# A six-stage transformer kernel: another queue for the maxima, another order of loads, and fused vector passes

### What does this kernel compute?

```python
x = layernorm(x + attn(x, Wqkv, bqkv, Wout, bout))   # 16 heads of 16, causal softmax
x = layernorm(x + gate(x, ctx, W_k, b_k, gamma, beta))
x = layernorm(x + ffn(x, W_g, W_u, W_d))
# gate:
kv = ctx @ W_k.T + b_k
sim = (x @ kv) @ kv.T * 256 ** -0.5
attn = softmax((sim - mean) * rsqrt(var + 1e-6) * gamma + beta)
# ffn, sign weights:
s = 127 / max(abs(rms_norm(x)))
xq = clip(round(s * rms_norm(x)), -128, 127) / s
out = (silu(xq @ sign(W_g).T) * (xq @ sign(W_u).T)) @ sign(W_d).T
```

### What was edited?

The maxima's transfers (`load_max`) go from SyncE's program to ScalarE's, one step later. The offsets of the early work of the four batches become 0, 3, 15 and 27 steps instead of 0, 3, 6 and 9. The value weights and their bias are loaded ahead of the inputs of batches 2 and 3; the feed-forward weights are loaded after step 10's transfers and the later stages' after step 26's; the signs of the feed-forward weights are taken at steps 30 to 35 instead of 12 to 17. GpSimd adds the output bias to the residual at step 12 of each batch. In the gate, subtract-and-multiply, gamma, beta (two half-tile instructions and two whole ones) become four half-tile instructions. In the rounding, one whole-tile instruction disappears.

```diff
+EARLY = (0, 3, 15, 27)
-            return [(b, s - 3 * b) for b in range(B)]
+            return [(b, s - EARLY[b]) for b in range(B)]
...
@@ sync
-                            if o == 6 * half + 8:
-                                load_max(sub, b, half)
...
-            for b in range(1, B):
-                load(X[:, 2 * b:2 * b + 2, :], x[:, 2 * b:2 * b + 2, :], f"xb{b}")
+            load(X[:, 2:4, :], x[:, 2:4, :], "xb1")
+            load(wqkv[:, :, 2 * D:3 * D], w[:, :, 2 * D:3 * D], "v")
+            load(bv[:, :], t["bv"].partition_broadcast(P), "bv")
             for b in range(2):
                 ones_row(b)
-            stream(0, -6, -1)
-            load(wqkv[:, :, 2 * D:3 * D], w[:, :, 2 * D:3 * D], "v")
-            load(bv[:, :], t["bv"].partition_broadcast(P), "bv")
+            for b in range(2, B):
+                load(X[:, 2 * b:2 * b + 2, :], x[:, 2 * b:2 * b + 2, :], f"xb{b}")
+            stream(0, -6, 0)
             load(cx[:, :], t["ctxT"], "ctx")
-            stream(0, -1, 4)
             load(bout[:, :], t["bout"].partition_broadcast(P), "a0")
...
             load(bet[:, :], t["beta"].partition_broadcast(P), "x1")
+            stream(0, 0, 10)
             load(raw[:, 0, :, :], t["wgT"].rearrange("(c p) n -> p c n", p=P), "f")
...
-            stream(0, 4, 9)
+            stream(0, 10, 26)
             load(pes[:, :, :], t["pe"], "w")
...
-            stream(0, 9, STEPS_END[0])
+            stream(0, 26, STEPS_END[0])
@@ gpsimd
+                    if sub == 0 and o == 12:
+                        if b == 0:
+                            pool.wait_ge(ld["a0"], 64)
+                        full(pool, "xT", 0, b)
+                        xb = X[:, 2 * b:2 * b + 2, :]
+                        pool.tensor_tensor(xb, xb, bout[:, :].unsqueeze(1).broadcast_to([P, 2, D]),
+                                           ALU.add).then_inc(x_biased, 1)
@@ scalar
+            def load_max(sub, b, half):
+
+                result(act, "mT", sub, b, half)
+                for e in range(2):
+                    dst = stk[64 * e + KQ:64 * e + KT, slot(b), 0, 4 * half:4 * half + 4, :].bitcast(F32)
+                    act.dma_start(dst.rearrange("p a (t q) -> p (a t) q", t=2),
+                                 mT[8 * e:8 * e + 8, half, :].bitcast(F32)).then_inc(m_land[slot(b)][half], 16)
...
+                        if o == 6 * half + 9:
+                            load_max(sub, b, half)
...
-                if sub == 0 and stop > 2 and 12 <= s < 18:
-                    sign_weights(s - 12)
+                if sub == 0 and stop > 2 and 30 <= s < 36:
+                    sign_weights(s - 30)
@@ vector
-                if sub == 0:
-                    dve.tensor_tensor(xb, xb, bout[:, :].unsqueeze(1).broadcast_to([P, 2, D]),
-                                      ALU.add).then_inc(ln_step[0], 1)
...
-                        a = dve.tensor_scalar(z[:, q, :], z[:, q, :], xmv[:, q, 0:1], xrs[:, q:q + 1],
-                                              ALU.subtract, ALU.mult)
+                        a = dve.scalar_tensor_tensor(z[:, q, :], z[:, q, :], xmv[:, q, 0:1], gam[:, :],
+                                                     ALU.subtract, ALU.mult)
...
-                    dve.tensor_tensor(z[:, :, :], z[:, :, :], gam[:, :].unsqueeze(1).broadcast_to([P, 2, D]),
-                                      ALU.mult).then_inc(x1_step, 1)
+                    for q in range(2):
+                        a = dve.scalar_tensor_tensor(z[:, q, :], z[:, q, :], xrs[:, q:q + 1], bet[:, :],
+                                                     ALU.mult, ALU.add)
...
-                    dve.tensor_tensor(z[:, :, :], z[:, :, :], bet[:, :].unsqueeze(1).broadcast_to([P, 2, D]),
-                                      ALU.add).then_inc(x1_step, 1)
...
-                        a = dve.tensor_scalar(xn[:, q, :], xn[:, q, :], fsc[:, q:q + 1], ROUND, ALU.mult, ALU.add)
+                        a = dve.tensor_scalar(xn[:, q, :], xn[:, q, :], fsc[:, q:q + 1], 127.0, ALU.mult, ALU.min)
...
-                    dve.tensor_scalar(xn[:, :, :], xn[:, :, :], ROUND, 127.0, ALU.subtract, ALU.min).then_inc(f_step, 1)
...
-                    dve.tensor_scalar(xn[:, :, :], xn[:, :, :], -128.0, None, ALU.max).then_inc(f_step, 1)
+                    dve.tensor_scalar(xn[:, :, :], xn[:, :, :], -128.0, ROUND, ALU.max, ALU.add).then_inc(f_step, 1)
...
-                    dve.tensor_copy(qT[:, :, :], bank[:, :].rearrange("p (c s) -> p c s", c=C)).then_inc(gread[n], 1)
+                    dve.tensor_scalar(qT[:, :, :], bank[:, :].rearrange("p (c s) -> p c s", c=C), ROUND, None,
+                                      ALU.subtract).then_inc(gread[n], 1)
```

More of the change, by code:

```diff
@@ L262, in build @@
         bias_q = sem("bias_q")
+        x_biased = sem("residual_biased")
         ln_step = [sem(f"ln{q}_step") for q in range(6)]
@@ L469, in after_last_group @@
                 eng.wait_ge(sems[n % 2], gk(3, g, n) - 7)
-        LN_STEPS = [4, 3, 3, 3, 3, 3]
+        LN_STEPS = [3, 3, 3, 3, 3, 3]
         block = ctx.enter_context(nc.Block())
@@ L687, in feed_forward @@
                 if o == 34:
-                    pe.wait_ge(f_step, 11 * b + 11)
+                    pe.wait_ge(f_step, 10 * b + 10)
                     transpose_batch(xn, "qT", b)
@@ L986, in load_stacks @@
                                      src[e, :, prs, :]).then_inc(stacked[slot(b)][half], 16)
[L988 to L994, removed]
             def stream(sub, start, end):
@@ L1181, in background @@
                         if o == 26:
-                            pool.wait_ge(x1_step, 9 * b + 3)
+                            pool.wait_ge(x1_step, 8 * b + 3)
                             pool.tensor_tensor(xrs[:, :], xve[:, :], mhalf[:, 0:2], ALU.pow).then_inc(x1_rstd, 1)
@@ L1187, in background @@
                         if o == 31:
-                            pool.wait_ge(f_step, 11 * b + 3)
+                            pool.wait_ge(f_step, 10 * b + 3)
                             pool.tensor_tensor(frs[:, :], fve[:, :], mhalf[:, 0:2], ALU.pow).then_inc(f_rstd, 1)
@@ L1337, in gated_softmax @@
                     if b > 0:
-                        act.wait_ge(x1_step, 9 * b)
+                        act.wait_ge(x1_step, 8 * b)
                     bank, n = full(act, "sim", b)
@@ L1341, in gated_softmax @@
                 if o == 28:
-                    act.wait_ge(x1_step, 9 * b + 7)
+                    act.wait_ge(x1_step, 8 * b + 6)
                     for q in range(2):
@@ L1617, in add_out @@
                 bank, n = full(dve, "out", sub, b)
+                if sub == 0:
+                    dve.wait_ge(x_biased, b + 1)
                 xb = X[:, 2 * b:2 * b + 2, :]
@@ L1651, in gated_softmax @@
             def gated_softmax(b, o):
-                at = 9 * b
+                at = 8 * b
                 if o == 19:
@@ L1676, in gated_softmax @@
                     for q in range(2):
-                        a = dve.tensor_scalar(z[:, q, :], z[:, q, :], xmv[:, q, 0:1], xrs[:, q:q + 1],
-                                              ALU.subtract, ALU.mult)
+                        a = dve.scalar_tensor_tensor(z[:, q, :], z[:, q, :], xmv[:, q, 0:1], gam[:, :],
+                                                     ALU.subtract, ALU.mult)
                     a.then_inc(x1_step, 1)
                     dve.wait_ge(x1_step, at + 4)
-                    dve.tensor_tensor(z[:, :, :], z[:, :, :], gam[:, :].unsqueeze(1).broadcast_to([P, 2, D]),
-                                      ALU.mult).then_inc(x1_step, 1)
+                    for q in range(2):
+                        a = dve.scalar_tensor_tensor(z[:, q, :], z[:, q, :], xrs[:, q:q + 1], bet[:, :],
+                                                     ALU.mult, ALU.add)
+                    a.then_inc(x1_step, 1)
                     dve.wait_ge(x1_step, at + 5)
-                    dve.tensor_tensor(z[:, :, :], z[:, :, :], bet[:, :].unsqueeze(1).broadcast_to([P, 2, D]),
-                                      ALU.add).then_inc(x1_step, 1)
-                    dve.wait_ge(x1_step, at + 6)
                     dve.reduce_max(xnm[:, :], z[:, :, :], AX.X, negate=True).then_inc(x1_step, 1)
@@ L1690, in gated_softmax @@
                     dve.reciprocal(xri[:, :], xsm[:, :]).then_inc(x1_step, 1)
-                    dve.wait_ge(x1_step, at + 8)
+                    dve.wait_ge(x1_step, at + 7)
                     for q in range(2):
@@ L1695, in gated_softmax @@
                     a.then_inc(x1_step, 1)
-                    dve.wait_ge(x1_step, at + 9)
+                    dve.wait_ge(x1_step, at + 8)
                     ln_stats(1, b)
@@ L1701, in feed_forward @@
             def feed_forward(b, o):
-                at = 11 * b
+                at = 10 * b
                 if o == 31:
@@ L1733, in feed_forward @@
                     for q in range(2):
```

(9 more changed lines are left out.)

### What does the profiler show before the change?

The page is one execution under the profiler, slowest core; times in us unless marked ns, Lnnn a source line. Parts: engine busy times, 40 slices in busy tenths (PEclk is TensorE's granted clock), DMA queues, the critical chain, the costliest instruction groups (busy, mean ns, idle before and its releaser), DMA issues. The chain is left out here.

```text
span 803.4 us, 12775 instructions
## 1 busy us (share of the span) xinstructions
PE 670.0 (83%) x4418; PEld 528.4 (66%) x4454; DVE 451.0 (56%) x979; ACT 279.9 (35%) x639; POOL 185.5 (23%) x222
## 2 busy tenths in 40 slices
PE   8346997867668899999999998877988799999993
PEld 7223564454545788898898887644555588888882
DVE  1221568577676655465464466533463367777777
ACT  4204343765142615262263152312344332222220
POOL 4200001121010404151152042430010123343421
PEclk9755999788779999999999999965998989999998
DMA  5988420010000001011020000694411001111101
GB/s 174 207 286 265 79 43 2 0 34 1 0 1 1 3 28 41 1 38 33 1 75 0 0 1 2 144 236 133 80 42 41 1 2 59 39 49 49 39 20 52
DMA packets 36893, 46.24 MB, mean 58 GB/s; under 512 B 4336, under 2 KB 28784, under 8 KB 36848
## 3 DMA queue, kind: packets, MB, share of 16 engines
q1 hardware_dynamic: 36848, 45.65, 21.2%
HBM read 31.81 MB, written 13.63 MB: 57 GB/s over the span
## 5 line engine op out<-in xcount | busy, mean ns | idle before, releaser
L1537 DVE TENSOR_REDUCE nmx<-pS 128x4 f32<-128x1024 f32 (+1 forms) x48 | 58.7, 1224 | 106.3 <-PE pS L518 106.3
L1278 ACT ACTIVATE pbuf<-pTO 128x1024 f32<-128x1024 f32 x48 | 49.1, 1023 | 112.8 <-PE pTO L538 112.8
L1128 POOL TENSOR_TENSOR pbuf<-pbuf,rinv 128x512 f32<-128x512 f32 x48 | 49.9, 1040 | 150.2 <-DVE rinv L1580 150.2
L1268 ACT ACTIVATE pbuf<-pS,nmax 128x128 f32<-128x128 f32 (+1 forms) x128 | 52.3, 417 | 92.5 <-DVE nmax L1574 92.4
L1134 POOL TENSOR_TENSOR rstd<-veps,mhalf 128x2 f32<-128x2 f32 x24 | 16.7, 697 | 278.2 <-DVE veps L1602 278.0
L1377 ACT ACTIVATE sg<-pS 128x512 f32<-128x512 f32 x34 | 20.3, 597 | 106.3 <-PE pTO L731 54.2
L918 PEld LDWEIGHTS pG<-wr,hid 128*128 128x128 f32 x408 | 53.2, 191 | 5.0 <-issue 2.5
L1953 DVE SCALAR_TENSOR_TENSOR X<-pG,cwe,X 128x256 f32<-128x256 f32 x136 | 56.2, 476 | 0.0
L918 PE MATMUL pG<-wr,hid 128*128 128x256 f32 x408 | 54.4, 283 | 2.2 <-DVE X L1953 2.2
L871 PE MATMUL pG<-stk,qr 128*128 128x512 f32 x192 | 51.5, 407 | 5.3 <-DVE prT L1756 3.2
L731 PE MATMUL pS<-XTr,wr 128*128 128x512 f32 x204 | 55.5, 409 | 0.0
(11 more groups left out here) (202 smaller groups left out, 1415.0 us busy)
## 6 DMA issues: line engine op xcount, KB each, us to landing
stk<-qk_stacks SPq DMA_DIRECT2D x64, 192.0 KB, 4.5
wqkv<-in_wexp SPq DMA_DIRECT2D x17, 384.0 KB, 3.0
qk_stacks<-kr SPq DMA_DIRECT2D x8, 512.0 KB, 8.4
qk_stacks<-qr SPq DMA_DIRECT2D x8, 512.0 KB, 9.2
ww<-in_wwide SPq DMA_DIRECT2D x8, 512.0 KB, 3.6
qk_stacks<-kr SPq DMA_DIRECT2D x8, 256.0 KB, 7.7
qk_stacks<-qr SPq DMA_DIRECT2D x8, 256.0 KB, 8.6
X<-in_x SPq DMA_DIRECT2D x4, 256.0 KB, 4.8
```

What stands on the lines that cost most here:

```text
L1128: pool.tensor_tensor(v, v, rinv[:, u % N_P, 0:n].unsqueeze(2).broadcast_to(list(v.shape)), ALU.mult).then_inc(normed.sem, 1)
L1268: e = act.activation(dst[:, h, :], src[:, h, :], ACT.Exp, bias=nmax[:, u % N_P, h:h + 1], accum_out=rsum[:, u % N_P, h:h + 1])
L1278: act.activation(pexp[:, n % N_E, :, :], pTT[:, :, :], ACT.Exp).then_inc(n_exp.sem, 1)
L1537: dve.reduce_max(dst, pSS[:, :, :].rearrange("p e (h k) -> p e h k", h=4 if kind == "first" else 2), AX.X, negate=True).then_inc(n_max.sem, 1)
```

### How long did it take before?

| what | before |
| --- | --- |
| time, median of 3 runs | 809.36 us (808.3 to 811.47) |
| the profiled execution: time, and its span | 805.84 us, 803.4 us |
| busy: TensorE, VectorE, ScalarE, GpSimd | 670.0, 451.0, 279.9, 185.5 us |
| transfers busy, mean of 16 engines, in 20 to 40, 40 to 60, 60 to 80, 80 to 100 us | 0.96, 0.89, 0.89, 0.41 |
| granted TensorE clock in the same stretches | 0.79, 0.59, 0.52, 1.00 |
| TensorE busy in the same stretches | 7.37, 9.34, 11.95, 18.25 us |

### Faster or slower?

Change in run time: -1.0%.

The changed kernel takes 802.03 us (median of 20 runs, 794.39 to 808.14) against 808.85 us of the kernel before (20 runs beside them, 803.16 to 812.27). The ratio is 0.990, with a 95% interval of 0.9878 to 0.9923: 1% of 808.85 is 8.1 us, and the interval is 6.2 to 9.9 us; the two medians lie 6.8 us apart. The profiled execution has a span of 794.1 us, 9.3 less than the 803.4 of before.

A forecast was written before the change was run, and what follows sets the result against it. The prediction held that the start waits for transfers in SyncE's one ordered queue, not for arithmetic. From 809 us it took 22 for the start, added 4 given back and took 6 for VectorE's work: 785 us, range 773 to 797.

The forecast's parts named there:

- three waits at the start: Start of the kernel: 13.94 us for value weights, 5.82 us issuing maxima, ScalarE's 34.46 us before the signs; all leave the path.
- the first scores of batch 1 (step 12): Start: set by batch 1's stacks, landing about 41 us, plus 1 to 2 us for value weights and bias: 42 to 43.
- batch 1's value projection (step 18): Start: three pairs of steps after step 12 put it near 53 us instead of 75.17, 22 us earlier.
- the price of the moved projections: Projections of batches 2 and 3 move into busier steps; counted within the 4 us allowed for everything given back.
- three pairs of steps of 2.5 us: Between steps 12 and 18: each pair 1.25 us waiting and 1.22 reduction, with batch 2's projections now between them.
- all that is given back: Both narrow attentions: moved projections and sign pass, batch 2's stacks queued behind feed-forward weights, ScalarE issuing maxima; 4 us allowed.
- all behind step 18: Everything after batch 1's value projection hangs on the step order and comes forward with it, by 22 us.
- the stacks of batch 2: Start: they queue behind the feed-forward weights; no size of its own, within the 4 us given back.
- ScalarE would not block on the maxima: Blocking 5.82 us at each of 16 half-batches' maxima would give some 870 us; called unlikely, slower overall 0.03.
- the vector part: VectorE: 2.8 us bias pass gone, one pass per batch fewer in normalisation and in rounding; about 6 us gained together.

### Why was the prediction wrong?

The prediction was 785 us, 24 less than before; 8.1 us less were measured (ratio 0.990, 0.988 to 0.992). The main cause of the gain's being so small is the new offsets of the early work, 0, 3, 15 and 27 steps. They put projections of batches 2 and 3, most of which had run before the first scores, between the pairs of scores, in both narrow attentions (stage 1 and stage 5). With the old offsets put back and all else as changed the kernel took 784.8 us, a ratio of 0.975 (0.966 to 0.983) to the kernel before. So the rest of the change was worth some 20 us (13.6 to 27.1), and the offsets took some 12 of them (4 to 21 by the ends of the two intervals).

- That three waits at the start, for the value weights, for the maxima and for the weights of the signs, leave the path: right. They no longer hold anything up but for 2.57 us at the first turned scores, which start at 50.3 us instead of 67.8.
- That the first scores of batch 1 (step 12) would be set by the landing of their stacks, at 42 to 43 us: wrong, the order of the steps set them, at 39.1 us with the old offsets and at 46.9 in the changed kernel. That batch 1's value projection (step 18) would come 22 us earlier, near 53: in the changed kernel its matmuls came at 62.0, 13.1 us earlier. With the old offsets they came at 52.5, 22.7 us earlier, and that this is beside the forecast is partly luck: step 12 was 3 to 4 us sooner than forecast, the six steps behind it took 13.4 us instead of the forecast's 10 to 11, and the forecast was meant for the kernel with the moved projections.
- **The step that failed is the price of the moved projections.** The prediction put three pairs of steps of 2.5 us behind step 12, "with batch 2's projections now between them"; that makes 50 us, so the 53 it gave left some 3 us for projections, and it looked for batch 2's in the wrong place. Batch 2's come before step 12, and between steps 12 and 18 come batch 3's. The third and the fourth reduction of maxima, around batch 2's, are 8.8 us apart in the changed kernel and 2.95 with the old offsets. At step 18 the changed kernel is 9.6 us behind the kernel with the old offsets. The projections had been cheap where they stood, in one nearly unbroken run at the higher clock while the stacks for the first scores were still on their way: without them the first scores started no sooner (24.7 us, 24.1 before). Where they stand now TensorE, which takes its work in order, does them while the pairs wait, and at a granted clock of 0.57 the eight matmuls of a key projection take 3.78 us instead of 1.99.
- That 4 us would cover all that is given back: wrong, and it is the second half of the same step. The prediction named both narrow attentions there, but it had no row of the second and no price for it. The helper that holds the offsets serves both. In stage 5 the changed kernel's lead (how much earlier its instructions start than in the kernel before) fell from 16.9 to 8.5 us, with waits of 6.0, 2.7, 6.8 and 5.0 us before the reductions; with the old offsets in stage 5 alone it rose from 12.6 to 16.7 there, and the ratio was 0.983.
- That all behind step 18 would come forward with it: right in the changed kernel (13.1 us there, 13.5 at the last maxima of stage 1), not with the old offsets, where the lead fell from 22.7 to 18.3 us, and to 15.6 where they were put back in stage 1 alone. Part of that is the stacks of batch 2, of which the prediction said that they would be held up behind the feed-forward weights: 2.2 and 4.9 us of waiting for them in these two kernels, none in the changed one.
- That ScalarE would not block on the maxima: right. Two issues took 1.3 to 1.9 us on it. With the maxima back on SyncE, under the new order of loads, the gain was gone (ratio 1.0016): the maxima of batch 1's second half were copied at 78.6 us, and their scores started at 92.2, behind the loads of later stages. So the separate queue is part of the gain as the loads were ordered. It is not what removed the wait at the start: on SyncE two issues took 1.52 us there, and the lead at step 18 was 15.0 us without the separate queue. Whether loads placed one step later would make the queue needless was not tested.
- That the vector part brings about 6 us: not shown. Alone it brought 4.4 us by the ratio, with an interval of 0.6 to 8.3, and nothing by the medians of all executions (807.78 and 807.19 us). By an estimate from the rows, 1.6 of the 2.8 us of the bias pass came back to VectorE as longer instructions beside GpSimd's.

The sum was 809 - 22 + 4 - 6 = 785. With what was measured in the profiled executions: 13.5 us ahead at the end of the first attention's maxima, 3.4 more to the end of the feed-forward stage (the vector part and whatever else differs there), 8.4 lost in stage 5, 0.8 won after it: 9.3 in the span.

Argued, not shown: how much of the late projections' cost is the lower clock and how much TensorE's order. No run moved the projections at the higher clock. An estimate from rows: between the third and the fourth reduction stand batch 2's transposes, a wait and its key projection, 1.12 + 0.88 + 3.78 = 5.8 us, which is what the gap grew by; in the kernel before the same three took 0.60, 0.78 and 1.99, 3.4 us. So some 2.4 us of the 5.8 would be the clock, and the larger part the order.

### What carries over to other kernels?

Work that is moved "to where it is needed" leaves a place where it may have cost nothing, under a wait for transfers and on a TensorE that was running at its higher clock. Price each moved piece at its new place, by the clock and the waits of that stretch, before the gain is counted. And look up every caller of a helper whose constant is changed: the stage that was not meant can lose as much as the meant one gains.

### What did the runs show of the hardware that had not been expected?

- Executions of the same program lie apart by several microseconds in one stretch. Up to stage 5 the changed kernel and the one with the old offsets in stage 5 alone are the same program, and at the end of the feed-forward stage one profile is 16.9 us ahead and the other 12.6. In 160 to 180 us the granted clock is 0.98 in one and 0.79 in the other; what makes it differ is open.
- Some VectorE instructions took three times as long beside one of GpSimd's. In the gate's first fused pass (two tensors and a per-row scalar, 128x256) eight instructions took 730 ns on average, in its second 524, but both have a median of 482. Two of the first pass took some 1.5 us each; they started at 177.29 and 210.03 us, within 0.1 us of GpSimd passes over two tensors (177.39 and 209.96, 1.53 and 1.26 us long).
- The issue of a transfer can hold its engine. Two small transfers took SyncE 5.82 us behind 3 MB of weights, and 1.52 us where the new order of loads put them ahead of these weights; on ScalarE's queue, ahead of them too, 1.90 us. So the order of the loads, and not the change of queue, shortened the issue. By the Trainium skill, "DMA: Bandwidth & Descriptors", section "Queues, rings and completion order", SyncE and ScalarE each own one ring on each of the same 16 transfer engines. The traces agree that the engines are shared: the maxima issued at 44.64 on ScalarE's queue were waited for until 50.33, with the engines at a share of 0.96.
